# Layer 0 by contraction slices, the row mixing between layers 0 and 1, and layer 1 with features as rows

**Profiler page.** The page is one execution under the profiler, slowest core; times in us unless marked ns, Lnnn a source line. Parts: engine busy times, 40 slices in busy tenths (PEclk is TensorE's granted clock), DMA queues, the critical chain, the costliest instruction groups (busy, mean ns, idle before and its releaser), DMA issues.

```text
span 117.0 us, 1491 instructions; the slowest of 8 cores (113.3 to 117.0 us)
## 1 busy us (share of the span) xinstructions
PE 103.2 (88%) x518; PEld 90.7 (78%) x518; DVE 88.8 (76%) x107; ACT 68.0 (58%) x92; POOL 68.8 (59%) x68
## 2 busy tenths in 40 slices
PE   4839997980999999999999999999999999995960
PEld 4738996770999998888888888988888888883740
DVE  4527864509999978999999157788994990999990
ACT  4135763139538849932906467879464923697740
POOL 2138731729888995559375816506759599994000
PEclk9999999998557888888888888888888888888888
DMA  3889979999999895780899999799894991983206
GB/s 98 179 283 318 316 247 265 279 323 301 311 308 329 284 260 193 289 331 14 303 353 261 294 280 263 205 283 308 308 353 67 331 389 42 360 289 112 52 7 172
DMA packets 6759, 29.12 MB, mean 249 GB/s; under 512 B 1192, under 2 KB 1280, under 8 KB 4832
## 3 DMA queue, kind: packets, MB, share of 16 engines
q0 software_dynamic: 3056, 18.42, 49.0%
q1 hardware_dynamic: 3696, 10.61, 30.4%
HBM read 27.97 MB, written 1.05 MB: 248 GB/s over the span
## 4 chain that ended last, share of the span: by engine, by line
PE 42%; DVE 21%; DMA 14%; POOL 14%; ACT 4%; issue 2%; SPq 1%; ACTq 0%
PE psum L695 22%; DVE ring L521 13%; PE psum L674 10%; DMA b_stage<-b,index_sb 9%; POOL stage L270 6%; DMA stage<-xw 5%; PE psum L717 4%; POOL a_stage L270 4%; DVE rows L592 3%; POOL stage L302 3%; DVE x L521 2%; ACT ring L416 2%; PE psum L662 2%; POOL stage L287 1%; PE psum L682 1%
## 5 line engine op out<-in xcount | busy, mean ns | idle before, releaser
L521 DVE TENSOR_TENSOR ring<-stage,ring 128x1024 fp32r<-128x1024 f32 x40 | 52.1, 1337 | 10.5 <-ACT ring L416 10.2
L416 ACT CAST ring<-stage 128x1024 fp32r<-128x1024 f32 x40 | 40.6, 1047 | 19.6 <-POOL stage L302 13.8
L270 POOL DMA_INDIRECT stage<-w,index_sb x17 | 24.9, 1463 | 20.8 <-DVE ring L521 16.8
L723 PE MATMUL psum<-ring,xs 128*128 128x512 f32 (+1 forms) x124 | 30.5, 412 | 1.3 <-DVE ring L521 1.3
L723 PEld LDWEIGHTS psum<-ring,xs 128*128 128x128 f32 x124 | 25.0, 219 | 6.3 <-issue 2.0
L695 PE MATMUL psum<-ring,x 128*128 128x512 f32 x96 | 25.7, 433 | 0.0
L695 PEld LDWEIGHTS psum<-ring,x 128*128 128x128 f32 x96 | 20.9, 219 | 4.1
L674 PE MATMUL psum<-xs,ring 128*128 128x256 f32 x96 | 15.2, 328 | 3.3 <-DVE ring L521 3.3
L674 PEld LDWEIGHTS psum<-xs,ring 128*128 128x128 f32 x96 | 14.8, 240 | 3.6 <-DVE ring L521 3.5
L302 POOL TENSOR_TENSOR stage<-stage,ident 128x256 f32<-128x256 f32 x15 | 16.1, 1075 | 0.6 <-DMA stage<-w,index_sb 0.3
L294 POOL TENSOR_TENSOR stage<-stage,ident 128x128 f32<-128x128 f32 x14 | 9.7, 699 | 9.0 <-DMA stage<-wa 7.0
(11 more groups left out here) (57 smaller groups left out, 89.9 us busy)
## 6 DMA issues: line engine op xcount, KB each, us to landing
stage<-wa SPq DMA_DIRECT2D x12, 512.0 KB, 10.6
stage<-xw SPq DMA_DIRECT2D x8, 384.0 KB, 6.3
out<-rows SPq DMA_DIRECT2D x3, 256.0 KB, 2.9
stage<-w,index_sb POOLq DMA_INDIRECT x17, 7.5
out<-rows SPq DMA_DIRECT2D x2, 128.0 KB, 2.4
a_stage<-a,index_sb POOLq DMA_INDIRECT x8
mask_sb<-mask SPq DMA_DIRECT2D x1, 64.0 KB
a_stage<-index SPq DMA_DIRECT2D x1, 43.5 KB, 3.0
```

The lines of the kernel that those rows point to most:

```text
L270: return nc.gpsimd.indirect_dma_start(out=to, out_offset=None, in_=table, in_offset=bass.IndirectOffsetOnAxis(ap=index_sb[:, column:column ...
L416: nc.scalar.copy(slot(chunk)[:, HI], stage_chunk(chunk)).then_inc(w_hi, 1)
L521: nc.vector.tensor_tensor(slot(chunk)[:, LO], stage_chunk(chunk), slot(chunk)[:, HI], ALU.subtract).then_inc(w_lo, 1)
L723: return nc.tensor.matmul(y2_ps(b, n), mixed[:, b // 2, k, b % 2].rearrange("p s r -> p (s r)"), slot(FIRST2 + b * KT + k)[:, part, PARTS[ ...
```

**Starting point.**

| | before |
|---|---|
| median of 3 executions | 118.21 us (117.41 to 119.3) |
| span of the profiled execution, slowest core | 117.0 us (cores 113.3 to 117.0) |
| PE (TensorE matmul) busy | 103.2 us, 88% |
| DVE (VectorE) busy | 88.8 us, 76% |
| ACT (ScalarE) busy | 68.0 us, 58% |
| POOL (GpSimd) busy | 68.8 us, 59% |
| HBM read | 27.97 MB, 248 GB/s over the span |

**Task.**

```python
# x: (32, 64, 1024) f32; every layer adds its result to x
def l0(x):  # one shared 1024x1024 weight, a bias, and a rank-16 adapter picked for each sample
    return einsum('bsi,oi->bso', x, W0) + bias0 + scale[id0] * ((x @ A0[id0].T) @ B0[id0].T)
def l1(x):  # the same with other adapters
    return einsum('bsi,oi->bso', x, W1) + bias1 + (x @ A1[id1].T) @ B1[id1].T
def l2(x):  # a 1024x1024 weight picked for each sample (8 to pick from)
    return einsum('bsi,boi->bso', x, W2[id2])
def l3(x):  # mixes the 64 rows of a sample, a 64x64 matrix picked for each sample
    return einsum('bct,bcd->bdt', x, W3[id3])
x = x + l0(x); x = x + l1(x); x = x + l2(x); x = x + l3(x)
```

**Modification.** All of layer 0 now runs by contraction slices with tokens as rows; x has loads of its own. Layer 0's two token tiles are copied to `rows` and mixed there, so the mixing matmuls, which also put features on the partitions, stand between layers 0 and 1. Layer 1 has features as rows and its results go straight to layer 2's operand. As mixing now precedes layer 1, its bias is multiplied by the column sums of the mixing matrices (`sums`). Both biases enter as rows of `b_lo`. The adapter B gathers fetch 64 partitions instead of 128, and ScalarE writes the second copy.

```diff
+X_PIECES = ((0, 2), (2, 4), (4, KT))
@@ SyncE
-            for k in range(KT):
-                sp.dma_start(stage_xw(k), xw[k]).then_inc(xw_in[k], 16)
...
+            load_x(0)
+            load(0)
+            load_x(1)
+            load(1, 2)
+            load_x(2)
+            load(*range(3, 12))
+            place_biases()
+            load(*range(12, FIRST2))
@@ GpSimd
+            fold(0)
             pool.wait_ge(index_ready, 1)
             gather_a(0, 0)
-            fold_head(2)
             gather_a(0, 1)
-            fold_head(3)
+            fold(1)
             gather_a(0, 2)
+            fold(2)
             gather_a(0, 3)
             gather_b(0)
...
+            fold(3)
             gather_w3(0)
             gather_w3(1)
@@ ScalarE
+            def lora_b(layer):
+                act.wait_ge(lora_b_in[layer], 16)
+                nc.scalar.copy(b_hi[layer][0:LOW, :], b_in[:, 0:FEATS]).then_inc(b_hi_ready, 1)
+                nc.scalar.copy(b_hi[layer][LOW:P, :], b_in[:, 0:FEATS]).then_inc(b_twice, 1)
...
+            def take_rows(t):
+                act.wait_ge(y0_done, t + 1)
+                nc.scalar.copy(rows[:, t, BANKS[0]], y0_ps(t, 0)).then_inc(left_rows, 1)
+            def take_x1(t, h):
+                act.wait_ge(mix_done, 2 * t + h + 1)
+                nc.scalar.copy(x1_of(t, h, HI), mix_ps(t, h).rearrange("p (k n) -> p k n", n=P)).then_inc(x1_hi, 1)
@@ VectorE, its order (ScalarE's is the same but for mix_matrices)
+            weights(4, 5)
             lora_a(0)
+            weights(6)
             lora_b(0)
             take_low(0)
+            mix_matrices()
+            weights(7)
+            take_sums()
+            lora_a(1)
+            weights(8, 9)
+            take_rows(0)
+            take_rows(1)
+            take_x1(0, 0)
+            take_x1(0, 1)
+            weights(10)
+            take_x1(1, 0)
+            take_x1(1, 1)
@@ TensorE
+            def layer0(k, tiles):
...
+                    for t in tiles:
+                        for n, cols in enumerate(BANKS):
+                            op = nc.tensor.matmul(y0_ps(t, n), xs[:, k, x, t * P:(t + 1) * P], slot(k)[:, w, cols],
                                                   start=k == 0 and (w, x) == (HI, HI), stop=False)
+            def layer1(o):
...
+                for h in range(2):
+                    ks = range(h * KT // 2, (h + 1) * KT // 2)
+                    pe.wait_ge(x1_hi, 3 + h)
+                    for w in (HI, LO):
+                        for k in ks:
+                            nc.tensor.matmul(y1_ps(o), slot(chunk)[:, w, k * P:(k + 1) * P], x1[:, k, HI],
+                                             start=k == 0 and w == HI, stop=False)
+                    pe.wait_ge(x1_lo, 3 + h)
...
             warm_up()
-            head()
+            for k in range(6):
+                layer0(k, range(TILES))
             low_products(0, xs)
-            for o in (HEAD, HEAD + 1):
-                tail(o)
-            for o in range(HEAD + 2):
-                lora0(o)
-            for o in range(HEAD + 2, KT):
-                tail(o)
-                lora0(o)
-            layer1(0, range(KT // 2))
+            layer0(6, range(TILES))
+            layer0(7, (0,))
+            lora0(0)
+            sums()
+            layer0(7, (1,))
+            lora0(1)
+            for t in range(TILES):
+                for h in range(2):
+                    mix(t, h)
+            layer1(0)
             low_products(1, x1)
-            layer1(1, range(KT // 2))
-            layer1(0, range(KT // 2, KT))
-            lora1(0)
-            layer1(1, range(KT // 2, KT))
-            lora1(1)
-            for t in range(TILES):
-                mix(t)
+            layer1(1)
+            layer1(2)
+            lora1(0, 1, 2)
+            for o in range(3, KT):
+                layer1(o)
+                lora1(o)
             for b in range(B - 1):
                 layer2(b, range(KT))
```

More of the change, by code:

```diff
@@ L66, with build @@
 IX_ALL = IX_W3 + TILES
[L69 to L78, removed]
+BIAS_HI, BIAS_LO, BIAS_HI2 = 64, 65, 96
+Y0_BANK, LOW_BANK, SUM_BANK = (4, 6), (0, 7), 3
+MIX_BANK = ((1, 2), (3, 0))
+Y1_BANK = (4, 5, 6, 1, 2, 3, 0, 4)
+Y2_BANK = ((5, 6), (7, 1), (2, 3), (0, 5, 4))
 WARM_UPS = 7
 def converted(chunk):
-    return chunk - TAIL0 + 1
-def build(nc, xw, wa, w2, a0, a1, b0, b1, w3, bias0, bias1, index, mask, out):
+    return chunk + 1
+def build(nc, xt, wa, w2, a0, a1, b0, b1, w3, bias, index, mask, out):
     ctx = ExitStack()
@@ L146, in stage_chunk @@
         def stage_chunk(chunk, n=1):
-            at = (chunk - TAIL0) % STAGES * FEATS
+            at = chunk % STAGES * FEATS
             return stage[:, at:at + n * FEATS]
@@ L223, in landed, with upper @@
             return w2_in[n % PAIRS_IN], 16 * (n // PAIRS_IN + 1)
-        def head_cut(k):
-            return (head_hi, k) if k > 0 else (first_hi, 1)
+        def upper(chunk):
+            return (w_hi, chunk) if chunk > 0 else (first_hi, 1)
         block = ctx.enter_context(nc.Block())
@@ new lines, in load_x, with load @@
+            def load_x(n):
+                first, end = X_PIECES[n]
+                sp.dma_start(x_in_sb[:, first:end], xt.rearrange("p (k n) -> p k n", k=KT)[:, first:end]).then_inc(
+                    x_in[n], 16)
+            def load(*chunks):
+                for chunk in chunks:
+                    if chunk >= STAGES:
+                        sp.wait_ge(w_lo, converted(chunk - STAGES))
+                    sp.dma_start(stage_chunk(chunk), wa[chunk]).then_inc(stage_in[chunk % STAGES], 16)
@@ L277, in gather_b, with fold @@
             def gather_b(layer):
-                gather(b_in[layer][:, :], (b0, b1)[layer], IX_B[layer]).then_inc(lora_b_in[layer], 16)
+                if layer > 0:
+                    pool.wait_ge(b_lo_ready, layer)
+                    pool.wait_ge(b_twice, layer)
+                gather(b_in[:, 0:FEATS + 1 - layer], (b0, b1)[layer], IX_B[layer], LOW).then_inc(lora_b_in[layer], 16)
             def gather_w3(t):
                 gather(w3_in_sb[:, t], w3, IX_W3 + t).then_inc(w3_in, 16)
[L283 to L295, removed]
+            def fold(*chunks):
+                for chunk in chunks:
+                    pool.wait_ge(*landed(chunk))
+                    at = chunk % KT * P
+                    diag = stage_chunk(chunk)[:, at:at + P]
+                    nc.gpsimd.tensor_tensor(diag, diag, ident[:, :], ALU.add).then_inc(
+                        folded if chunk < FIRST2 else w2_folded, 1)
             def fold_w2(pair):
@@ L355, in _ @@
             fold_w2(PAIRS2 - 1)
-            for chunk in SINGLES:
-                fold(chunk)
+            fold(*SINGLES)
         def slot_is_free(eng, chunk):
             if chunk >= FIRST2 + RING and chunk < FIRST2 + CYCLE:
-                eng.wait_ge(y1_done, TILES)
+                eng.wait_ge(y1_done, KT)
                 return
@@ L367, in slot_is_free @@
                 return
[L368 to L371, removed]
+            if before < FIRST1:
+                eng.wait_ge(w0_used, before + 1)
             elif before < FIRST2:
@@ L382, in a_of, with a_split_of, small_loads, take_x @@
             return a_in[:, layer].rearrange("p b (k r) -> p b k r", r=RANK)
[L384 to L395, removed]
+        def a_split_of(part):
+            return a_split[:, :, part].rearrange("p k (b r) -> p b k r", r=RANK)
         @block.scalar
         def _(act):
[L399 to L407, removed]
+            def small_loads():
+                act.dma_start(index_in_sb, index).then_inc(index_in, 16)
+                act.dma_start(bias_in_sb[:, :], bias).then_inc(bias_in, 16)
+                act.dma_start(mask_sb[:, :], mask).then_inc(mask_in, 16)
+            def take_x(n):
+                first, end = X_PIECES[n]
+                act.wait_ge(x_in[n], 16)
+                nc.scalar.copy(xs[:, first:end, HI], x_in_sb[:, first:end]).then_inc(x_hi, 1)
             def weights(*chunks):
@@ L500, in _, with fills @@
         def _(dve):
+            def fills():
+                nc.vector.memset(low_ones[0][LOW:3 * P // 4, :].bitcast(F32), 1.0).then_inc(fills_ready, 1)
+                nc.vector.memset(low_ones[0][3 * P // 4:P, :].bitcast(F32), 0.0).then_inc(fills_ready, 1)
+                for layer in range(2):
+                    nc.vector.memset(b_lo[LOW:P, layer, :].bitcast(F32), 0.0).then_inc(fills_ready, 1)
+                nc.vector.memset(w3_mix[:, :, :], 0.0).then_inc(mix_zero, 1)
+                nc.vector.memset(ones[:, :], 1.0).then_inc(ones_ready, 1)
             def gather_indices():
@@ L593, in add_out @@
                                             ALU.add).then_inc(out_ready, 1)
-            nc.vector.memset(low_ones[LOW:P, :].bitcast(F32), 1.0).then_inc(fills_ready, 1)
-            nc.vector.memset(b_lo[1][LOW:P, :].bitcast(F32), 0.0).then_inc(fills_ready, 1)
-            nc.vector.memset(w3_mix[:, :, :], 0.0).then_inc(mix_zero, 1)
```

(173 more changed lines are left out.)

291 lines of the change are left out of this document (127 added, 164 removed).

**Forecast.** From 29.06 us on, TensorE's remaining work and its clock were taken to set the time. From 118.2 us, 4.3 came off for mixing done before layer 1 and 2 for DMA and a shorter wait: 112.0 us, range 106.5 to 117.0.

**After the run.** New time over old: 1.092, so slower.

| | before | after |
|---|---|---|
| median | 117.81 us (4 executions, 117.15 to 119.3) | 129.11 us (4 executions, 128.82 to 130.9) |
| ratio to before | | 1.092, 95% interval 1.085 to 1.099 |
| span of the profiled execution | 117.0 us | 127.3 us (cores 123.5 to 127.3) |
| PE, DVE, ACT, POOL busy | 103.2, 88.8, 68.0, 68.8 us | 100.0, 88.0, 66.6, 66.5 us |

A forecast was written before the change was run, and what follows sets the result against it.

The forecast's parts named there:

- What bounds the kernel: Whole kernel from 29.06 us: TensorE has almost no gap, so its work left and its clock set the time.
- Chunks freed one by one in layer 1 and 0.5 MB less to gather help the DMA: Loads at 45 to 60 us, DMA share only 0.66: these help and, with a likely slightly shorter wait, gain 2 us.
- Layer 1 starts near 43 us with the mixing done, 4.3 us gained: End of layer 0: 14.3 us of work follow the wait's end at 29 us, mixing included, which gains 4.3 us.
- The wait near 29 us and the low clock after it stay: TensorE's 3.3 us wait for weights stays, now for chunk 7, ending at 29 us; the low clock follows.
- The strongest way to end slower: Layers 0 to 1: late mixing matrices, second gap, low clock; 4 us waiting plus 5 us clock, 121 us; slower 0.08.

**Why the prediction missed.**

The forecast was 112.0 us (106.5 to 117.0), with a chance of 0.08 for slower; the changed kernel takes 129.11 us where the one before took 117.81.

The main cause: layer 2's weights come late. There are eight staging places, a pair of them is fetched only when the chunks eight places ahead are converted, and these conversions now stand, in the programs of ScalarE and VectorE, behind work that waits for TensorE (the column sums of the mixing matrices, the copies of layer 0's result, the mixing) and for the late adapter of layer 1. Between 35 and 62 us the loads run at 113 GB/s instead of 264, 3.7 MB fall behind, and only 0.5 MB of them is work that the change saves. Little of it is made up later: the loads run at 276 GB/s from 62 to 105 us against 268 before, and at 299 from 77 to 90 us with the DMA engines busy at a share of 0.98. With four more staging places, two converted ones fewer and the order untouched the changed kernel took 119.74 us: 9.4 of the 11.3 us are back.

Point by point:

- *What bounds the kernel.* The prediction said that the time goes by how much of TensorE's work is left, as TensorE has almost no gap after 29 us. This is the step that failed. Loads that must come in time were no term of its sum. In the kernel before, the chain of work that ended last followed TensorE only up to 78 us and ran through conversions, folds and gathers from there (DMA at a share of 0.85 from 62 to 105 us), and the change held the loads back. In the changed kernel that chain has no TensorE work at all. With 64 of layer 1's 192 matmuls left out (some 7.5 us) the changed kernel took 128.51 us instead of 129.11.
- *Chunks freed one by one in layer 1 and 0.5 MB less to gather help the DMA.* This gain of up to 2 us looked at converted places that TensorE frees. The wait was for staging places that VectorE's conversions free: GpSimd waited 10.1, 4.0 and 8.2 us for them before its first three pair gathers. The low DMA share between 45 and 60 us was read as room; but GpSimd waited for conversions three times there, 6.4 us in all, so the stream already stood on them.
- *Layer 1 starts near 43 us with the mixing done, 4.3 us gained.* It started at 48.0 us, 4.6 us later than before. The sum had seven slices done at 29 us; at 30.2 us six were. The copy, mix and split left TensorE idle 2.1 us (1.3, 0.4 and 0.4), where 1.5 were allowed. So the 4.3 us of mixing were paid for in full on TensorE's side, at a better clock, and that side does not set the end.
- *The wait near 29 us and the low clock after it stay.* The wait, for chunk 7 now, ended at 37.4 us and was 1.6 us long instead of 3.3, and the granted clock from 29 to 37 us was 1.00 instead of 0.57. From 35 to 62 us it was 1.00 where it had been 0.81. It did not make up for the weights of layer 2, which were not there.
- *The strongest way to end slower* was named as late mixing matrices, a second gap at the boundary and the low clock, 121 us. The boundary was the right place, but it was priced on TensorE alone. Its price is what ScalarE and VectorE do not convert while they stand in it. In a version with conversions and folds moved ahead, leaving the chain of copy, mix and split out took the time from 128.06 to 119.87 us, both with four cores or more at a granted clock of 0.78 to 0.85; the work of the chain itself is in that.

Four things hold the conversions, and they hide each other in part. The first is the column sums: ScalarE waited 6.0 us for them ahead of chunks 8 and 9, and the first pair gather for these chunks until 44.1 us. The second is the gather of layer 1's adapter B. It is issued at 45.4 us behind a gather that waits, and lands at 53.6; with this gather alone moved up, to 33.8 us, the kernel took 126.74 us. The Trainium skill, "DMA: Bandwidth & Descriptors", Rules for kernel authors, says to issue a DMA early and wait for it late; the trace agrees, ScalarE waited 4.3 us for the late B and VectorE's conversions stood behind. The third is the chain of copy, mix and split between the layers. The fourth is that GpSimd's folds stand behind its waiting gathers: with B early and four conversions ahead of the adapter work the chain could be left out and the time was still 125.0 us, with the sums and the folds both left as holds. The Trainium skill, "PSUM — Partial Sum Buffer", Engine vs sequencer instructions, has the queues of ScalarE, VectorE and GpSimd as strict first in, first out. The trace agrees: with B early and conversions moved ahead of the sums and the mixing the first pair gather started at 39.4 us instead of 44.1, but the fourth then waited 7.75 us, and the time was 126.42 us.

What stays open: how the 8.2 us of the chain divide into waits and its own work, what the column sums and the folds cost each by itself, since neither was moved alone, and the last 1.8% that the twelve places leave, in which TensorE still waits 3.1 us for the first slice's lower half and 4.6 us for layer 2's weights.

**What to carry to other kernels.**

Before an order is changed, follow each transfer back to what frees its buffer: where that is an in-order engine, every instruction put ahead of it that waits for another engine is a wait of the loads. A stretch in which the DMA share dips while a compute engine is full need not be spare room: here it was a stream that stood on its buffers, and the waits of the issuing engine told so. The bytes that a run is behind at a given time, less those that it no longer has to move, divided by the rate when saturated, estimate the cost of a hole (3.2 MB at 299 GB/s, 10.8 us here, 11.3 measured). If leaving out one hold changes little, leave out others with it, since they may hide it: the chain between the layers was worth 1.6 us in one version and 8.2 in another, in which folds and conversions stood ahead.

**What was not expected of the hardware.**

The granted clock did not go by how full TensorE was. On the slowest core of the kernel before it was 0.81 from 37 us to the end, with TensorE busy all the time to 105 us. In the changed kernel it was 1.00 from 35 to 90 us, also from 62 to 77 us, where TensorE was busy the whole 15 us; its matmuls of 256 columns came every 0.12 us instead of 0.13. With twelve staging places all eight cores had 1.00 from 62 to 90 us with TensorE busy throughout. In the version with folds and conversions moved ahead four cores had 0.81 and four 1.00 from 62 to 77 us in one execution, with TensorE full on all eight; over the whole run that is 0.81 to 0.82 against 0.93 to 0.96, and spans of 123.9 to 125.9 us against 119.1 to 121.6. What decides between the two is not shown.
